# First four layernorm tiles of a graph network kernel: three norms moved from VectorE to GpSimd, with VectorE's statistics reordered

## The edit

VectorE's work for tiles 0 to 3 is put into a function of its own. The norm of tile 0 stays on VectorE. The norms of tiles 1, 2 and 3 go to GpSimd, behind its constants and ahead of its reduction over the edge extremes. VectorE now takes the first half of the next tile's statistics before the reciprocal of a tile, and the second half after it. A new semaphore, `ln_scale`, tells GpSimd that a reciprocal is there.

```diff
@@ block.gpsimd, behind the constants
+            for t in range(1, EARLY):
+                b = t % 2
+                pool.wait_ge(ln_scale, t)
+                if t >= 2:
+                    pool.wait_ge(turned, 2 * t - 2)
+                pool.tensor_scalar(first_y[b], xin[t % XIN], mv[0:TN, 2 * b:2 * b + 1], rstd[0:TN, b:b + 1],
+                                   ALU.subtract, ALU.mult).then_inc(ln_out, 1)
             pool.wait_ge(prep, 3)
@@ block.vector
+            def early_tiles():
+
+                def half(t, h):
+                    s = 12 * (t % 2) + 6 * h
+                    dve.bn_stats(st[0:TN, s:s + 6],
+                                 xin[t % XIN][:, h * HALF:(h + 1) * HALF]).then_inc(ln_step, 1)
+                    ln_steps[0] += 1
+
+                def gather(t):
+                    b = t % 2
+                    dve.wait_ge(ln_step, ln_steps[0])
+                    if t >= 3:
+                        dve.wait_ge(ln_out, t - 1)
+                    dve.bn_aggr(mv[0:TN, 2 * b:2 * b + 2], st[0:TN, 12 * b:12 * b + 12]).then_inc(ln_var, 1)
+
+                def scale(t):
+                    b = t % 2
+                    dve.wait_ge(ln_std, t + 1)
+                    ins = dve.reciprocal(rstd[0:TN, b:b + 1], std[0:TN, b:b + 1])
+                    if t:
+                        ins.then_inc(ln_scale, 1)
+                    else:
+                        ins.then_inc(ln_step, 1)
+                        ln_steps[0] += 1
+
+                dve.wait_ge(ld_x[0], LANDED)
+                half(0, 0)
+                half(0, 1)
+                gather(0)
+                for t in range(1, EARLY):
+                    dve.wait_ge(ld_x[t], LANDED)
+                    half(t, 0)
+                    scale(t - 1)
+                    if t == 1:
+                        dve.wait_ge(ln_step, ln_steps[0])
+                        normalise(first_y[0], xin[0], 0)
+                    half(t, 1)
+                    gather(t)
+                scale(EARLY - 1)
...
-                    if t and t + 1 < t1:
+                    if t + 1 < t1:
                         first_variance(t + 1)
...
-                    if t == 0:
-                        first_variance(1)
-
-            first_norms(0, EARLY)
+
+            early_tiles()
```

More of the change, by code:

```diff
@@ L374, in build @@
         ln_var, ln_std, ln_step, ln_out = sem("ln_var"), sem("ln_std"), sem("ln_step"), sem("ln_out")
+        ln_scale = sem("ln_scale")
         turned, turned_out = sem("turned"), sem("turned_out")
```

## What the kernel has to compute

```python
def _layernorm(x, axis=-1, eps=1e-05):
    m = jnp.mean(x, axis=axis, keepdims=True)
    v = jnp.var(x, axis=axis, keepdims=True)
    return (x - m) / jnp.sqrt(v + eps)

def _L0_gnn_ref(x, edge_index, edge_weight, wenc, benc, wdec, bdec, conv_weight, lin_weight):
    h = jax.nn.sigmoid(x @ wenc.T + benc)
    h2 = h @ conv_weight
    src, dst = (edge_index[0], edge_index[1])
    msgs = h2[src] * edge_weight[:, None]
    agg = jax.ops.segment_sum(msgs, dst, num_segments=x.shape[0])
    hout = agg + h @ lin_weight.T
    return hout @ wdec.T + bdec
...
    x = x + _L0_gnn_ref(_layernorm(x, axis=-1), edge_index, edge_weight, ...)
    x = x + _L0_ffn_ref(_layernorm(x, axis=-1)[None], L0_ffn_rhs)[0]
    x = x + _L1_gnn_ref(_layernorm(x, axis=-1), L1_gnn_W1, ...)
    x = x + _L1_ffn_ref(_layernorm(x, axis=-1)[None], L1_ffn_W_r, ...)[0]
```

## Baseline

| what | value |
| --- | --- |
| measured time, median of 3 runs | 1131.35 us (1129.72 to 1132.79) |
| the profiled execution's own time | 1130.57 us |
| its span | 1128.8 us |
| granted TensorE clock, mean | 0.998 |
| PE busy | 1098.1 us (97%) |
| DVE busy | 734.7 us (65%) |
| ACT busy | 494.7 us (44%) |
| POOL busy | 426.6 us (38%) |

### Its profile

One profiled execution on the slowest core, in us unless ns is written; L12 is line 12 of the kernel. 1 busy time (PEld: TensorE's weight loads), 2 busy tenths in 40 slices (PEclk: granted clock), 3 DMA queues, 4 the chain that ended last, 5 costly groups with the idle time before them and its releaser, 6 DMA issues.

```text
span 1128.8 us, 14903 instructions
## 1 busy us (share of the span) xinstructions
PE 1098.1 (97%) x4996; PEld 816.3 (72%) x4996; DVE 734.7 (65%) x1438; ACT 494.7 (44%) x867; POOL 426.6 (38%) x394
## 2 busy tenths in 40 slices
PE   5999999999998999999999999999999999999998
PEld 3666656555676655577778778777789987789976
DVE  6899999857589887766785875856432366432232
ACT  8644444422068501344553644537553433653310
POOL 2133333473166011155453453574333333333331
PEclk9999999999999999999999999999999999999999
DMA  9100100242043300010000000010122222222226
GB/s 244 55 1 1 36 28 11 73 131 55 22 134 121 103 1 1 18 56 1 1 19 1 1 1 1 1 38 19 41 79 79 71 68 75 75 75 75 75 75 201
DMA packets 32265, 61.09 MB, mean 54 GB/s; under 512 B 2667, under 2 KB 21450, under 8 KB 32195
## 3 DMA queue, kind: packets, MB, share of 16 engines
q1 hardware_dynamic: 32195, 60.18, 17.9%
HBM read 55.06 MB, written 5.12 MB: 53 GB/s over the span
## 4 chain that ended last, share of the span: by engine, by line
PE 86%; DVE 8%; ACT 3%; issue 2%; POOL 1%; DMA 0%; DVEq 0%; SPq 0%; ACTq 0%
PE ps L1730 21%; PE ps L1776 18%; PE ps L1795 10%; PE ps L1595 8%; PE ps L1649 6%; PE ps L1529 6%; PE ps L1541 3%; PE ps L1513 3%; PE ps L1640 3%; PE ps L1548 3%; PE ps L1502 2%; PE ps L1626 1%; PE ps L1515 1%; DVE arena_high L646 1%; DVE st L628 1%
## 5 line engine op out<-in xcount | busy, mean ns | idle before, releaser
L588 POOL TENSOR_TENSOR w_lo<-w_raw,w_hi 128x1024 fp32r<-128x1024 f32 x48 | 115.4, 2403 | 208.7 <-ACT w_hi L1324 206.6
L583 POOL TENSOR_TENSOR m_lo<-m_scratch,m_hi 125x500 fp32r<-125x500 f32 (+1 forms) x120 | 137.4, 1154 | 145.2 <-ACT m_hi L1334 145.2
L1730 PE MATMUL ps<-g_hi,m_hi 125*125 125x512 f32 x400 | 160.0, 400 | 2.2 <-DVE state L963 2.2
L1730 PE MATMUL ps<-g_lo,m_hi 125*125 125x512 f32 x400 | 158.2, 395 | 0.0
L1730 PE MATMUL ps<-g_hi,m_lo 125*125 125x512 f32 x400 | 157.8, 395 | 0.0
L1776 PE MATMUL ps<-w_hi,x_hi 128*125 128x512 f32 x320 | 126.6, 396 | 1.1 <-DVE x_lo L1076 1.1
L1776 PE MATMUL ps<-w_hi,x_lo 128*125 128x512 f32 x320 | 126.1, 394 | 0.0
L1776 PE MATMUL ps<-w_lo,x_hi 128*125 128x512 f32 x320 | 126.1, 394 | 0.0
L1334 ACT ACTIVATE m_hi<-m_scratch 125x500 fp32r<-125x500 f32 (+1 forms) x120 | 66.3, 552 | 122.4 <-PE ps L1730 69.2
L945 DVE TENSOR_TENSOR m_scratch<-ps,arena_low 125x500 f32<-125x500 f32 (+1 forms) x120 | 69.4, 584 | 67.8 <-ACT ps L1359 66.1
L1513 PE MATMUL ps<-win_hot,lo_hot 125*125 125x220 f32 x320 | 113.1, 435 | 0.1
(11 more groups left out here) (182 smaller groups left out, 2213.5 us busy)
## 6 DMA issues: line engine op xcount, KB each, us to landing
w_raw<-in_W_ffn SPq DMA_DIRECT2D x48, 512.0 KB, 3.4
arena_high<-in_x SPq DMA_DIRECT2D x10, 448.0 KB
arena_high<-in_rhs SPq DMA_DIRECT2D x8, 512.0 KB, 3.5
arena_low<-in_rhs SPq DMA_DIRECT2D x8, 512.0 KB, 4.0
arena_low<-in_x SPq DMA_DIRECT2D x7, 448.0 KB
out_x<-arena_low SPq DMA_DIRECT2D x1, 2240.0 KB
arena_low<-in_W SPq DMA_DIRECT2D x1, 2048.0 KB, 8.9
arena_high<-in_wenc_t SPq DMA_DIRECT2D x4, 500.0 KB, 9.4
```

Source lines behind the costliest of these rows:

```text
L583: pool.tensor_tensor(m_lo[0:TN, p % RING, m], m_scratch[0:TN, p % RING, m], m_hi[0:TN, p % RING, m].bitcast(F32), ALU.subtract).then_inc(l ...
L588: pool.tensor_tensor(split_view(w_lo[b][:]), raw_view(w_raw[raw][:]), split_view(w_hi[b][:].bitcast(F32)), ALU.subtract).then_inc(w_lo_set, 1)
L1730: last = pe.matmul(bank(t % ACCS), lhs[0:TN, slot, m], rhs_s[0:TN, s, :], start=(s == 0 and i == 0), stop=(s == NT - 1 and i == 2))
```

## Measured

Run time went up by 0.92%.

The changed kernel takes 1140.9 us (median of 5 runs, 1139.5 to 1141.83) against 1131.14 us of the kernel before in the same runs: ratio 1.0092, 95% interval 1.0081 to 1.0102. It is 9.8 us slower, where 0.0 to 0.4 us of gain was forecast.

A forecast was written before the change was run, and what follows sets the result against it. The prediction took TensorE, busy for 97% of the span, as the bound; an earlier start of the encoder's products was to gain 0.0 to 0.4 us against 1130, giving 1131.2 us, range 1129.2 to 1133.2.

The forecast's parts named there:

- What bounds the front: Start of the kernel, first 19 us: the start of the encoder's products at 18.95 us counts, TensorE being busy from there.
- The price of a norm on GpSimd: Norms of tiles 1 to 3 on GpSimd: 1.2 us each with one input, judged from neighbouring GpSimd instructions.
- The likeliest case: GpSimd's norm takes 1.2 us; the turn of tile 2 starts at 14.1 instead of 14.15 us.
- the case against: GpSimd's norm takes 2.5 us; products start about 1.4 us late, time 1132.8 us; slower by over 0.3%: chance 0.07.
- VectorE then waits for ScalarE's edge weights.: VectorE, in the front: free a microsecond earlier, but it then waits for ScalarE's edge weights, behind the same copies.
- The small prize: Whole change, in the front: 0.0 to 0.4 us gained, against 1130.
- The step that was to give it: Tile 1's statistics end perhaps 0.4 us earlier in the new order, so tile 2's root comes at about 12.4 us.

## Review

### Why the prediction was wrong

The main cause of the loss is what the three norms do to GpSimd's queue. On GpSimd each takes 3.81 us instead of 0.81 us on VectorE, which starts the encoder's products 5.1 us late (24.09 us instead of 18.95). Behind them stands GpSimd's change of code for its reduction over the edge extremes, 6.38 us that were hidden in an idle time before and now lie open, with VectorE waiting for the result. The prediction failed in these two steps: it took 1.2 us for a norm on GpSimd, and had no term for the change of code. The changed kernel took 1140.9 us against 1131.14 us. With VectorE's wait for the reduction taken out (it then read the unreduced extremes) and all else of the change kept, it took 1135.71 us against 1130.99 us: about 5 us of the 9.8 us belong to that wait, the rest to the late start of the products. The wait alone, made in the kernel before by one short GpSimd instruction, cost 4.3 us, so the two costs nearly add up: 4.7 and 4.3 us, of 9.8.

Point by point:

- **What bounds the front.** The prediction took the start of the encoder's products for what counts, as TensorE is busy from there on. Half right. With the wait for the reduction taken out the products started at 24.74 us, 5.8 us later than before, and the time was 4.7 us longer. But the prediction left out a second condition: the norm of tile 4 must be ready when the products of the first four tiles end. Before, it was done at 31.00 us and they ended at 32.50 us, 1.5 us to spare. After, it was done at 40.12 us, while they had ended at 37.38 us, and TensorE stood idle for 2.8 us.
- **The price of a norm on GpSimd: mis-sized.** The likeliest case had 1.2 us, got from the time of a memset, and the case against it 2.5 us, from the operation with two input tiles. The norm measured 3.81 us, longer than both. Neither neighbour bounded it. Both have one operation at most for each element and the norm has two, but that is only part of it: with one operation in place of two the norm's instruction measured 2.85 us, still more than 2.5, and with two operations on constants 3.69 us. What makes the rest is open. The Trainium skill, GPSIMD Engine Reference, section 4.1 on the choice of engine, says that an operation with one input runs roughly at line rate. This case doesn't agree for this form; 3.81 us for 1024 columns is the number to go by.
- **The change of code on GpSimd: a term that was missing.** The prediction had nothing for it. The trace of the kernel before showed it twice: two configuration instructions at 4.9 us, ahead of the reduction's long wait, and two more at 17.6 us, with 7.0 us of idle time put down to issue between the reduction and the next ordinary instruction. In every trace the pair ahead of the reduction came right behind the last ordinary instruction there, so the three norms moved it from 4.9 to 21.3 us. One instruction of 0.47 us, added to the kernel before behind the fourth norm, was enough to uncover it: 5.88 us of idle time ahead of the reduction, and 1135.29 us against 1130.99 us. The Trainium skill, GPSIMD Engine Reference, section 2.1 on dispatch, states that the first call to freshly loaded code pays about 6 us with no visible instruction; the traces agree, with 5.88 to 6.65 us ahead of the reduction.
- **"VectorE then waits for ScalarE's edge weights."** It did, for 2.84 us, and then waited another 4.50 us for the reduction, which the prediction took to be done by then.
- **The small prize.** That little was to be had was right. With the new order of the statistics alone, all norms on VectorE, the kernel took 1130.63 us against 1130.99 us, ratio 0.9999. The step that was to give it missed all the same: the root of tile 2, which was to come at about 12.4 us, came at 12.68 us (12.76 before). VectorE asked for tile 1 earlier and waited 0.36 us for its rows, so the statistics of tile 1, and ScalarE's queue behind them, came only 0.09 us earlier and not 0.4 us.
- **The case against.** It was 1132.8 us, 8 us short, since it had one of the two terms, and that one too small.
- **The clock.** When TensorE ran out of work at about 37 us, the granted clock of the stretch from 32.5 to 46 us was 0.83 instead of 1.00; from 41.5 to 48 us it was 0.50, that is 1.2 GHz, behind idle times of 2.8 and 1.2 us. There eight of the encoder's matmuls took 4.78 us where eight later ones took 2.81 us. With the wait for the reduction taken out the gap was gone, and that stretch was at 1.00. This is an effect of the wait, and counted in its 5 us.

How much of the 9.8 us shorter norms alone would save, with the change of code still open behind them, isn't settled. With other GpSimd instructions in place of the three norms (one on two constants, one with a single operation, one broadcast multiply, so that the values are no norms), 8.4 us in all instead of 11.4, the kernel took 1138.76 us in its one execution, against 1139.5 to 1141.83 us for the changed kernel. Its first norm began 1.3 us later, as its rows landed later, and the edge loop still began 1.1 us earlier (54.36 against 55.43 us).

### What to carry to other kernels

Before work is put on an engine that looks idle, look at what its idle time hides: here a change of code of 6.4 us, to be seen only as configuration instructions and as idle time without a releaser ahead of the next instruction. Where another engine waits for a GpSimd reduction over partitions, look for ordinary GpSimd instructions just ahead of it; one of 0.5 us there cost 4.3 us here. And price an instruction by one of the same form, with the same operations and inputs: on the same 125x1024 tile GpSimd took between 1.89 and 3.81 us, by the form alone.

### What was not expected of the hardware

- GpSimd's tensor_scalar on 125x1024 fp32 takes 3.81 us with two operations and per-partition scalars, 3.69 us with two constants, and 2.85 us with one operation; a tensor_tensor multiply with the scalar broadcast takes 1.89 us, less than the tensor_scalar that does the same multiplication (the last three were measured once each).
- VectorE's short operations can be held up beside GpSimd's: with the norms on GpSimd a copy of 125x160 took 1.12 us and a cast of 125x320 1.06 us, where the kernel before has 0.24 and 0.32 us. Beside the tensor_tensor on GpSimd the copy took 1.82 us and ended 0.1 us after it (18.11 + 1.82 against 17.93 + 1.89 us). The Trainium skill, SBUF — State Buffer, section "Who interferes with whom", says that VectorE's copies, casts and tensor_scalars can enter a mode with two ports, in which VectorE and GpSimd lock each other out for a whole instruction. The copy beside the tensor_tensor fits that, and so do the cast and a tensor_scalar of 1.09 us (0.24 before), which each ended 0.1 to 0.2 us after a norm on GpSimd. The copy of 1.12 us doesn't: it ran from 17.73 to 18.85 us, inside the third norm (17.52 to 21.34 us), and behind it four tensor_scalar operations kept their 0.24 us while that norm ran. What holds VectorE up is open.
- The rows of the second tile landed at different times: VectorE waited 0.36 us for them in the changed kernel's trace, 1.00 us in that without the wait for the reduction, 1.35 us in that with other GpSimd instructions and 1.64 us in that of the new order alone. An order that asks for a tile earlier can meet its transfer.
